# Another DRAM layout for the orders between two transforms, and no hold of the table loads

**Trace summary.** How to read it: one execution, slowest core, us unless ns; L and a number is a source line. 1 busy time by engine, 2 the same in 40 slices (tenths; PEclk the granted TensorE clock), 3 DMA queues, 4 the chain that set the end, 5 groups by cost and what they waited for, 6 DMA issues and landing times.

```text
span 580.6 us, 12484 instructions; the slowest of 8 cores (569.8 to 580.6 us)
## 1 busy us (share of the span) xinstructions
PE 470.2 (81%) x4788; PEld 355.7 (61%) x4788; DVE 334.6 (58%) x847; ACT 295.4 (51%) x821; POOL 232.8 (40%) x310
## 2 busy tenths in 40 slices
PE   0446565564169698999898999999999999999996
PEld 0334344443158586987577976688776777566662
DVE  0523632125165625475477988898836677478674
ACT  1034444234136533466456775376745666556673
POOL 2122441224120342005553077752255565366664
PEclk9999955556589989999899999999999999999999
DMA  8999999998599989878620002100000000100100
GB/s 249 321 319 319 330 337 327 330 332 286 154 321 305 344 287 321 293 233 310 232 78 1 2 19 73 38 1 1 2 2 1 36 2 1 38 2 0 38 2 37
DMA packets 23547, 91.78 MB, mean 158 GB/s; under 512 B 3840, under 2 KB 10368, under 8 KB 15168
## 3 DMA queue, kind: packets, MB, share of 16 engines
q1 hardware_dynamic: 16432, 74.73, 38.7%
q0 software_dynamic: 4240, 13.90, 7.4%
q10 hardware_dynamic: 2816, 2.36, 1.5%
HBM read 86.78 MB, written 4.19 MB: 157 GB/s over the span
## 4 chain that ended last, share of the span: by engine, by line
PE 51%; DMA 23%; DVE 11%; ACT 5%; issue 5%; POOL 4%; SPq 1%; ACTq 0%; DVEq 0%; POOLq 0%
DMA table<-in_table 20%; PE bank L526 11%; PE bank L720 10%; PE bank L234 9%; PE bank L734 6%; PE bank L627 2%; DMA z_tok<-z 2%; DVE ch_k L1144 2%; PE bank L549 2%; DVE acc_u L1240 1%; PE bank L559 1%; PE bank L672 1%; POOL acc_u L1338 1%; PE bank L660 1%; DVE ch_v L1144 1%
## 5 line engine op out<-in xcount | busy, mean ns | idle before, releaser
L234 PE MATMUL bank<-table,x_scaled 128*32 128x128 f32 x2048 | 96.8, 347 | 60.5 <-DMA table<-in_table 38.3
L234 PEld LDWEIGHTS bank<-table,x_scaled 128*32 128x32 f32 x2048 | 74.5, 138 | 77.0 <-issue 75.6
L1349 POOL DMA_DIRECT2D w_raw<-in_w_all x49 | 27.4, 560 | 153.0 <-DVE w_below L1027 101.0
L1338 POOL TENSOR_TENSOR acc_g<-acc_g 128x256 f32<-128x256 f32 x44 | 37.2, 845 | 62.8 <-DVE acc_g L1240 62.5
L720 PE MATMUL bank<-yt_hi,w_ternary 128*128 128x256 f16 x264 | 59.6, 273 | 0.9 <-DVE ch_v L1144 0.8
L720 PE MATMUL bank<-yt_lo,w_ternary 128*128 128x256 f16 x264 | 59.6, 272 | 0.0
L242 ACT ACTIVATE z_stage<-bank 128x512 f32<-128x512 f32 x32 | 19.1, 596 | 76.4 <-PE bank L234 76.4
L1240 DVE SCALAR_TENSOR_TENSOR acc_g<-bank,w_scale,acc_g 128x256 f32<-128x256 f32 x88 | 38.4, 478 | 32.1 <-ACT acc_g L943 32.1
L526 PE MATMUL bank<-xt_hi,wa_hi 128*128 128x256 f16 x192 | 52.4, 273 | 0.0
L526 PE MATMUL bank<-xt_hi,wa_lo 128*128 128x256 f16 x192 | 52.3, 273 | 0.0
L526 PE MATMUL bank<-xt_lo,wa_hi 128*128 128x256 f16 x192 | 52.3, 273 | 0.0
(11 more groups left out here) (210 smaller groups left out, 1157.1 us busy)
## 6 DMA issues: line engine op xcount, KB each, us to landing
table<-in_table SPq DMA_DIRECT2D x64, 1024.0 KB, 9.5
w_raw<-in_w_all POOLq DMA_DIRECT2D x53, 256.0 KB, 7.7
x_in<-in_x SPq DMA_DIRECT2D x1, 2056.0 KB, 12.4
out<-h SPq DMA_DIRECT2D x8, 256.0 KB, 2.1
z<-z_stage SPq DMA_DIRECT2D x112, 16.0 KB
z_tok<-z ACTq DMA_DIRECT2D x6, 256.0 KB, 3.8
dft_sb<-in_dft SPq DMA_DIRECT2D x1, 512.0 KB, 20.7
w_tok<-z ACTq DMA_DIRECT2D x2, 256.0 KB, 9.5
```

The source lines that it names most:

```text
L234: mm = self.nc.tensor.matmul(out, flat[:, j, m * R:m * R + GROUP], table[:, i, j, :], start=(j == 0 and m > 0), stop=(j == J - 1), tile_po ...
L1338: nc.gpsimd.tensor_tensor(first, first, second, ALU.add).then_inc(sems[f"{kind}_sum"], 1)
L1349: pool.dma_start(raw_of(kind, i), w_all[A_PIECES + i if kind == "m" else i]).then_inc(raw_loaded[n % RAW_RING], 16)
```

**Old kernel.**

| | us |
|---|---|
| median of 3 runs (579.89 to 636.79) | 581.92 |
| profiled execution, its time | 582.36 |
| profiled execution, span of its slowest core | 580.6 |
| spans of the 8 cores | 569.8 to 580.6 |
| TensorE busy in the span | 470.2 |
| DMA share of 16 engines, 0 to 40, 40 to 80, 80 to 120 us | 0.94, 0.98, 1.01 |
| DMA share, 200 to 240, 240 to 280, 280 to 300 us | 0.93, 0.78, 0.42 |
| TensorE busy, 400 to 580 us | 173.47 |
| Table load of 1 MB, median from issue to landing | 9.5 |

**Task.**

```python
# tokenizer: x is (32, 256, 257, 2), N = 32
coeff = jax.lax.complex(xi[..., 0], xi[..., 1]) * sqrt_eig
x = jnp.einsum('nlm,mlk->nkm', coeff, pct)                 # Legendre sums, one (l, k) table per order m
h = jnp.fft.irfft(x, n=512, axis=-1, norm='forward')       # (32, 256, 512)
# one layer
h = h + gated_delta_net(layernorm(h), ...)                 # projections of 512x512, depthwise conv, recurrence
h = h + bitlinear_ffn(layernorm(h), ...)                   # 512 -> 2 x 1408 -> 512, ternary weights by groups of 128
```

**Change tried.** The DRAM tensor `z` is now indexed by the partition that the DFT will want it on, then by a row of unit, part (real or imaginary) and sequence, then by two orders' latitudes. A store writes 16 runs of 1 KB where it wrote 32 runs of 512 bytes. A unit's load is one transfer, with one run of 4 KB for each partition, where it was two transfers with runs of 1 KB. So that the rows come in this order, VectorE scales the coefficients of the two units in separate instructions, twice as many. The DFT reads its weights at other places of the same tile. The wait that held table 32 is gone.

```diff
     def store(self, eng, pair):
         for g in range(GROUPS):
-            src = self.stage[pair % S_RING][g * GROUP:g * GROUP + R, :].rearrange("r (s k) -> r s k", s=2 * SLOTS)
-            at = (n * GROUPS + g) * 2 * SLOTS
-            dst = self.z[half, at:at + 2 * SLOTS].rearrange("s r k -> r s k")
-            eng.dma_start(dst, src).then_inc(self.stored[pair % S_RING], 16)
+            rows = self.stage[pair % S_RING][g * GROUP:g * GROUP + R, :].rearrange("r (x k) -> r x k", x=2)
+            dst = self.z[half, sl(2 * GROUPS * n + 2 * g, 2)].rearrange("x r k -> r x k")
+            eng.dma_start(dst, rows).then_inc(self.stored[pair % S_RING], 16)
...
-    z = nc.dram_tensor("z", [BLOCKS, ORDERS - 1, R, P], F32, kind="Internal").ap()
+    z = nc.dram_tensor("z", [BLOCKS, P, R, 2 * P], F32, kind="Internal").ap()
...
         for s in range(L_STEPS):
-            if s == H_STEPS:
-                sp.wait_ge(z_loaded[0], 32)
             lg.load(sp, s)
...
-            pe.wait_ge(z_loaded[pair_of(u)], 32 * (block_of(u) + 1))
+            pe.wait_ge(z_loaded[pair_of(u)], 16 * (block_of(u) + 1))
             bank_free(pe, job, u)
+            orders = z_in(u).rearrange("p (c n e k) -> p c n e k", c=2, n=TT, e=2)
             for e in range(2):
-                for c in range(2 * e, 2 * e + 2):
-                    mm = nc.tensor.matmul(bank(job, u)[:, sl(e * T, T)], z_in(u)[:, c, sl(i * P, P)],
-                                          dft_sb[:, c, :], start=(c == 2 * e), stop=(c == 2 * e + 1))
+                for c in range(2):
+                    mm = nc.tensor.matmul(bank(job, u)[:, sl(e * T, T)], orders[:, c, i, e, :],
+                                          dft_sb[:, 2 * e + c, :], start=(c == 0), stop=(c == 1))
...
-            view = z[block_of(u)].rearrange("(x e) (c n) k -> e x c n k", e=2, c=2)[:, :, :, sl(TT * pair_of(u), TT)]
-            for e in range(2):
-                act.dma_start(z_in(u)[:, 2 * e:2 * e + 2, :], view[e].rearrange("x c n k -> x c (n k)")).then_inc(z_loaded[pair_of(u)], 16)
+            at = sl(pair_of(u) * R // PAIRS, R // PAIRS)
+            act.dma_start(z_in(u), z[block_of(u), :, at, :].rearrange("x r k -> x (r k)")).then_inc(z_loaded[pair_of(u)], 16)
...
-                nc.vector.tensor_tensor(
-                    lg.xs[:, j, lo:hi, :].rearrange("p m (c n) -> p m c n", c=2), xv[:, lo:hi],
-                    eig[:, j, lo:hi].unsqueeze(2).unsqueeze(3).to_broadcast([P, hi - lo, 2, SEQS]),
-                    ALU.mult).then_inc(x_scaled, 1)
+                for u in range(PAIRS):
+                    ins = nc.vector.tensor_tensor(
+                        lg.xs[:, j, lo:hi, sl(4 * u, 4)].rearrange("p m (c n) -> p m c n", c=2), xv[:, lo:hi, :, sl(TT * u, TT)],
+                        eig[:, j, lo:hi].unsqueeze(2).unsqueeze(3).to_broadcast([P, hi - lo, 2, TT]), ALU.mult)
+                ins.then_inc(x_scaled, 1)
```

More of the change, by code:

```diff
@@ L185, with sl @@
            g_sum=FC, u_sum=FC, silu=FC, hid=FC, hid_hi=FC, hid_lo=FC)
+def sl(a, n):
+    return slice(a, a + n)
 class Legendre:
@@ L403, in z_in @@
     def z_in(u):
-        return (w_of[1] if u == 1 else z_tok)[:, :, :].rearrange("p t x -> p (t x)").rearrange("p (c x) -> p c x", c=DC)
+        return (w_of[1] if u == 1 else z_tok)[:, :, :].rearrange("p t x -> p (t x)")
     def yt_of(r):
@@ L435, in level_cols @@
         return ap.rearrange("p t (b e i) -> p e t b i", e=2, i=1 << lv)[:, odd_blocks]
-    sl = lambda a, n: slice(a, a + n)
     def after(eng, step, i, k=None):
@@ L990, in vector_program @@
                     xv = xin[:, j, :, :].rearrange("p n (m c) -> p m c n", c=2)
-                    nc.vector.tensor_tensor(lg.xs_last[:, j, SEQS:R], xv[:, ORDERS - 1, 0, :],
-                                            eig[:, j, ORDERS - 1:ORDERS].to_broadcast([P, SEQS]), ALU.mult)
-                    nc.vector.memset(lg.xs[:, j, 0, SEQS:R], 0.0).then_inc(x_scaled, 1)
+                    imag = lambda b: b.rearrange("p (u c n) -> p c u n", u=PAIRS, c=2)[:, 1]
+                    nc.vector.tensor_tensor(imag(lg.xs_last[:, j, 0:R]), xv[:, ORDERS - 1, 0, :].rearrange("p (u n) -> p u n", u=PAIRS),
+                                            eig[:, j, ORDERS - 1:ORDERS].unsqueeze(2).to_broadcast([P, PAIRS, TT]), ALU.mult)
+                    nc.vector.memset(imag(lg.xs[:, j, 0, :]), 0.0).then_inc(x_scaled, 1)
         def setup(_):
```

**Estimate beforehand.** Bound by transfers up to about 200 us, and behind that by TensorE's fixed order. Terms -6 + 3 - 2.5 + 0.3 gave about -5 us, -6 with 1 us from the loads' fewer packets: 576 us, range 568 to 583.

**After the run.** New time over old: 1.0081, so slower.

The changed kernel takes 584.41 us (median of 5 runs, 583.7 to 585.2), the kernel before 580.36 us in the same comparison. The ratio is 1.0081, with a 95% interval of 1.0055 to 1.0106: slower by 0.8%, clear of noise, and above the top of the predicted range. In a few executions of any of these kernels the cores of one die show a lower granted clock and the time is 5 to 10% longer, as in the 636.79 us of the kernel before; the ratios, and the means over executions further down, leave these out.

A forecast was written before the change was run, and what follows sets the result against it.

The forecast's parts named there:

- Step 1: Behind the turn, 160 to 200 us: tables travelling early return 6 us of TensorE's 7.5 us idle time.
- Step 2: At the turn: store, weight pieces and orders' load share the engines with tables; store and weights cost some 3 us more.
- Step 3: Stores and loads: fewer packets, at 49 ns each, save 2.5 us before the turn and 1 us in the loads.
- Step 4: Orders' load at the turn: in runs of 4 KB among tables it takes about 7 us, against 9.5 us seen before.
- Step 5: Start of the kernel: VectorE's scaling in twice as many instructions costs perhaps 0.3 us.
- The way to the other side: At the turn: tables crowd out store, weight pieces and load; TensorE starts on the orders 8 us late, kernel 586 us.

**Why the prediction was wrong.**

The main cause of the measured outcome, +0.8%, is the removed hold of the table loads. The hold's line taken out alone, in the old layout, gave 1.0077; the whole change gave 1.0081; the new layout with the hold kept gave 0.9999. Without the hold the first DFT starts 5.29 us later (160.06 us against 154.77, mean of the cores), because what it waits for now shares the DMA engines with tables: the last stores to DRAM, then the load that reads them back.

**Step 1: without the hold, 6 of TensorE's 7.5 idle us behind the turn come back.** This failed, and with it the sign. The turn is the stretch in which the first half's orders are stored and read back and the first DFT starts. The step took TensorE's idle time behind it as time that tables in hand would give back. The waits for tables were real: of the 7.5 us on the slowest core the profile ties 3.0 us to table loads, and most of the rest to nothing. But another wait stood behind them. In the kernel before, TensorE waited up to 1.6 us for a table ahead of its transposes and then between nothing and 2.5 us for VectorE's normalization of the orders; in the changed kernel this wait for a table is gone, and the one for the normalization is 2.46 us on all 8 cores. The projections of the first unit began 15.2 us behind the start of the first DFT before and 14.5 us after, and the next unit's DFT 62.7 us before and 63.1 us after: by then the gain was gone. In all eight kernels measured that distance is 62.2 to 63.1 us, while the first DFT's start moved from 153.7 to 167.9 us. What fills these 62 us was not taken apart.

Over the 40 us from the DFT's start TensorE was idle for 5.2 us before and 3.8 us after (mean of the cores, where the prediction took 7.5 us from the slowest one). Part of even these 1.4 us is slower work and no gain. From 10 to 20 us behind the DFT's start the granted clock was 0.92 before and 0.79 after; a Legendre step takes 1.08 us at the upper level and 1.93 us at the lower. Busy time multiplied by the granted clock, over the first 20 us, is about 13.6 us before and 13.8 us after.

What sets the end is when the first DFT starts. In the two traces the time from there to the end is 420.5 us before and 419.2 us after, 1.29 us less, but a single execution is not that exact. The means over all executions show nothing that came back (us; the span is the mean of the cores, the start of the DFT is from one trace):

```
                                              executions   span    more than   DFT starts
                                                                   before      later by
before                                            28      573.47
new layout, hold kept                             10      573.77     0.30       -1.04
no hold, weight pieces behind the request         10      576.12     2.65        2.95
hold only until the stores have landed             9      577.14     3.67        3.82
old layout, no hold                                9      578.54     5.07        5.51
the whole change                                   5      578.87     5.40        5.29
no hold, three Legendre steps before the DFT       4      587.25    13.21       13.16
hold, three Legendre steps before the DFT          4      586.45    12.41       13.00
```

The last two are set against 5 executions of the kernel before that were run with them, of 574.04 us; the whole change was not run side by side with the 28, and the medians of its own comparison lie 4.05 us apart. Where the DFT starts later, the kernel takes 0.9 to 1.0 us longer for each us.

The prediction saw that the ring holds three tables, and took its worth as 6 us all the same. In fact the ring stood full and the DMA engines then fell to a share of 0.10: they idled for 10.4 us instead of 6.7 us. To let TensorE do three Legendre steps before the DFT made the kernel slower by 2%, and the time behind the DFT no shorter without the hold (420.1 us) and 3 us shorter with it (417.1 us); as the granted clock was lower there too, this does not settle what early steps would be worth alone.

**Step 2: stores, weights and load cost 3 us more among the tables.** The mechanism was right, the size less than half. From the end of the last Legendre step to the DFT it took 18.2 us instead of 11.2, which is 6.9 us more. Of this, 4.7 us are the wait for the last stores (7.5 us instead of 2.8), 2.6 us the copy that stood behind a weight piece, and 0.3 us the issue of the stores; the load gives back 0.7 us. With the weight pieces moved out of ScalarE's way the stores still took 8.0 us, and the kernel 1.0035 of the time before, so that the pieces' place is about half of the loss. With a hold that ended at the landed stores the orders' load took 11.3 us, and the ratio was 1.0050. So neither part can do without the hold. With the last Legendre step 1.65 us earlier and 1.29 us less behind the DFT's start, the 6.9 us make up the 4.00 us that lie between the two traces.

The Trainium skill, "DMA: Bandwidth & Descriptors", section "Issuing engines are not separate DMA queues", says that transfers issued by different engines end on the same 16 DMA engines and interleave there. This trace agrees: the stores go out on ScalarE's queue and the tables on SyncE's, and with tables under way the stores take 7.5 us for 2.8.

**Step 3: fewer packets bring 2.5 us before the turn and 1 us in the loads, at 49 ns a packet.** Mostly failed. The orders' queue went from 2816 to 960 packets, and its share of the span was 1.5% with the hold and 1.3% without it, in either layout; in two more kernels of 960 packets without the hold it was 1.5%. The same 1.5% spread over 960 packets would be 145 ns each: the price of 49 ns was a mean that held the bytes and the waits for other traffic, not a cost of the packet. Of the layout something small may be seen ahead of the turn: the last Legendre step of the first half ended at 143.55 and 143.18 us in the two kernels with the old layout, and between 141.90 and 142.62 us in four with the new one, about 1.1 us. It does not show in the time, 0.9999, nor in the mean spans above.

**Step 4: the load in 4 KB runs takes 7 us among tables.** The run length was not what counted. With tables asked for at the same moment it took 11.3 us, and in the changed kernel 5.5 us, when the tables had mostly landed (DMA share 0.67 from 156 to 160 us on one core). Unit 1's load took 8.6 us with the new layout and the hold, 9.5 us with the old, and 5.3 and 4.9 us without the hold in the new and the old.

**Step 5: scaling in twice as many instructions costs 0.3 us.** It got faster, by 1.5 us of VectorE's time (below), and nothing of that shows in the kernel's time.

**The way to the other side** was named: tables crowd out store, pieces and load, TensorE starts on the orders 8 us late, 586 us. The start was 5.29 us late, and the time 584.41 us. It was treated as the exception and was the ordinary case. The signs stood in the trace of before: a load of the second unit, which shared the engines with tables, took 9.5 us against 3.8 us for the median one, the same could have been expected of the store, and ScalarE asked for the orders from behind four weight pieces that came over the same DMA engines.

What stays open: why four stores of 16 KB need 7.5 us among the tables. The share of the engines and a longer confirmation of the write were not told apart. In the Trainium skill, "DMA: Bandwidth & Descriptors", the section "Anatomy of one DMA — SWDGE (gpsimd) path" puts most of the fixed cost of a transfer that GpSimd issues into the confirmation that the last byte landed, and says that it can be long where DRAM is written. The stores here go out on ScalarE's queue, and no run shows that part by itself. A ring deeper than three tables was not tried either.

**What to carry to other kernels.**

A gap in the DMA engines' share need not be time to be won: ask first whether the transfers that would fill it are on the path, and who waits on the small ones that they will meet. Here 0.21 of idle share was the price of a store and a load that went through undisturbed, and to fill it with prefetch cost more than it brought. Nor does an engine's wait for a late transfer come back whole: read what the engine would wait for next. Prefetch ran ahead here by no more than the ring's three buffers, and it brought nothing where its reader was held up by something else. Where a store, its confirmation and the load of the same data lie on the critical path, try holding the bulk loads back for all of it; here a hold that ended at the store moved the loss into the load.

**What was not expected of the hardware.**

VectorE scaled the same elements faster in twice as many instructions. Groups by shape, core 0, from 10 to 24 us (count, busy us, mean ns of one, idle us before); first the kernel before:

```profile
L982 DVE TENSOR_TENSOR x_scaled<-x_in,eig 128x648 f32<-128x648 f32 x2 | 2.4, 1264 | 0.0
...
L982 DVE TENSOR_TENSOR x_scaled<-x_in,eig 128x256 f32<-128x256 f32 x2 | 1.1, 586 | 12.6 <-DMA x_in<-in_x 12.6
```

And the changed kernel:

```profile
L984 DVE TENSOR_TENSOR x_scaled<-x_in,eig 128x324 f32<-128x324 f32 x4 | 1.7, 488 | 0.0
...
L984 DVE TENSOR_TENSOR x_scaled<-x_in,eig 128x128 f32<-128x128 f32 x4 | 0.9, 288 | 12.9 <-DMA x_in<-in_x 12.9
```

648 elements took 1264 ns in one instruction, and 2 x 488 = 976 ns in two of 324. Over all shapes it was 8.2 us before and 6.7 us after, and cores 4 and 7 show the same within 0.1 us. The new form has an innermost run of two elements instead of four; why it is faster was not examined. The second surprise is the stores: four of 16 KB took 2.4 to 3.0 us from the last issue to the request that waits for them without tables, and 7.5 to 9.7 us with them (means of the cores, four kernels each), which is more than the 5.5 us of the 512 KB load that followed them once the tables had landed.
